# Loading and using an index list in two halves of its columns, with the folded weights' products moved among VectorE's later steps

## What was changed

`src` is loaded in two halves of each list's columns (1923 and 1924 of 3847), by six transfers in place of three, each half with a semaphore of its own. The load of the rows from 96 on still waits for GpSimd's fill of the padding. VectorE makes its four steps on `src` once for each half. ScalarE still waits for the whole of `src`. The body that adds the biases and takes the folded weights from PSUM becomes a function `fold(r)`: round 0 is called after the edge weights' maximum and the first form of `word_b`, round 1 after the last step on `word_a`. The waits for the turned weights (`gate_w`) and the biases move there with it.

```diff
@@ -306,8 +306,9 @@
         word_a, word_b = [planes[:, v, 0:EW].bitcast(I32) for v in range(2)]
         scratch = attr_room[:, 0:EW].bitcast(I32)
         placed = late[:, 0, 0:EW].bitcast(I32)
-        src_in = sem("src_in")
-        src_void = sem("src_void")
+        src_in = [sem(f"src_in{i}") for i in range(2)]
+        HALF_COLS = (slice(0, EW // 2), slice(EW // 2, EW))
+        assert EW // 2 < LAST
         beyond = taken_words[:, soon + EW:soon + EW + -(-EW // 2)].bitcast(BF16)[:, 0:EW]
         counted_at = soon + EW + -(-EW // 2)
         assert counted_at + NT + NB + C <= NB * 4 * FRONT
@@ -345,10 +346,15 @@
 
                     whole = (C - 1) * EW
                     edge_attr = attr.rearrange("e o -> (e o)")
-                    sp.dma_start(src_i[0:HELD, :], src[0:HELD * EW].rearrange("(w t) -> w t", w=HELD)).then_inc(src_in, 16)
-                    sp.wait_ge(src_void, 1)
-                    sp.dma_start(src_i[HELD:C - 1, :], src[HELD * EW:whole].rearrange("(w t) -> w t", t=EW)).then_inc(src_in, 16)
-                    sp.dma_start(src_i[C - 1:C, 0:LAST], src[whole:E].rearrange("(w t) -> w t", w=1)).then_inc(src_in, 16)
+                    for i, cols in enumerate(HALF_COLS):
+                        sp.dma_start(src_i[0:HELD, cols], src[0:HELD * EW].rearrange("(w t) -> w t", t=EW)[:, cols]).then_inc(src_in[i], 16)
+                        if i == 0:
+                            sp.wait_ge(padded, 2)
+                        sp.dma_start(src_i[HELD:C - 1, cols],
+                                     src[HELD * EW:whole].rearrange("(w t) -> w t", t=EW)[:, cols]).then_inc(src_in[i], 16)
+                        end = min(cols.stop, LAST)
+                        sp.dma_start(src_i[C - 1:C, cols.start:end],
+                                     src[whole + cols.start:whole + end].rearrange("(w t) -> w t", w=1)).then_inc(src_in[i], 16)
                     for to, edges, landed in ((attr_in, edge_attr, attrs_in), (dst_i[:, 0:EW], dst, edges_in)):
                         sp.dma_start(to[0:HELD, :], edges[0:HELD * EW].rearrange("(w t) -> w t", t=EW)).then_inc(landed, 16)
                         sp.dma_start(to[HELD:C - 1, :], edges[HELD * EW:whole].rearrange("(w t) -> w t", t=EW)).then_inc(landed, 16)
@@ -356,7 +362,8 @@
                         sp.dma_start(to[C - 1:C, LAST:EW],
                                      edges[E - (EW - LAST):E].rearrange("(w t) -> w t", w=1)).then_inc(landed, 16)
                         sp.dma_start(to[C:P, :], edges[0:(P - C) * EW].rearrange("(w t) -> w t", t=EW)).then_inc(landed, 16)
-                    sp.wait_ge(src_in, 48)
+                    for i in range(2):
+                        sp.wait_ge(src_in[i], 48)
                     sp.wait_ge(attrs_in, 80)
                     sp.wait_ge(edges_in, 80)
 
@@ -365,8 +372,8 @@
                 nc.gpsimd.memset(attr_room[:, (NT - 1) * H:NT * H], 0.0)
                 nc.gpsimd.memset(h[:, NT - 1, 0:H], 0.0).then_inc(padded, 1)
                 pool.wait_ge(padded, 1)
-                nc.gpsimd.memset(src_i[HELD:P, :], NP).then_inc(src_void, 1)
-                pool.wait_ge(src_void, 1)
+                nc.gpsimd.memset(src_i[HELD:P, :], NP).then_inc(padded, 1)
+                pool.wait_ge(padded, 2)
                 nc.gpsimd.iota(lane_no_i[:], pattern=[[0, 1]], base=0, channel_multiplier=1).then_inc(const, 1)
                 nc.gpsimd.iota(iota_i, pattern=[[1, P]], base=0, channel_multiplier=0).then_inc(const, 1)
                 nc.gpsimd.iota(tile_step_i[:], pattern=[[P, NT]], base=0, channel_multiplier=0).then_inc(const, 1)
@@ -418,7 +425,8 @@
                         act.dma_start(w_node[HA - 1:HA, r, 0:G], bih[r:r + 1, :]).then_inc(biases, 16)
                         act.dma_start(bias[HA - 1:HA, r, 0:2 * H], bhh[r:r + 1, 0:2 * H]).then_inc(biases, 16)
                         act.dma_start(bias[HA - 1:HA, r, 3 * H:4 * H], bhh[r:r + 1, 2 * H:G]).then_inc(biases, 16)
-                act.wait_ge(src_in, 48)
+                for i in range(2):
+                    act.wait_ge(src_in[i], 48)
                 act.wait_ge(below_ready, 1)
                 for m in range(EARLY // 2):
                     count_below(m)
@@ -445,24 +453,23 @@
                 nc.vector.memset(pad_rows[:], NOWHERE)
                 nc.vector.tensor_copy(iota_units[:], along(iota_i, 2))
                 nc.vector.tensor_copy(lane_no[:], lane_no_i[:]).then_inc(begun, 1)
-                dve.wait_ge(src_in, 48)
-                nc.vector.tensor_scalar(word_a, src_i[:], -1.0, float(TH - 1 + OFF), ALU.mult, ALU.add).then_inc(places_ready, 1)
-                step(nc.vector.tensor_scalar(scratch, src_i[:], float(TH), -2.0 ** 31, ALU.is_lt, ALU.mult))
-                dve.wait_ge(places_ready, 1)
-                nc.vector.scalar_tensor_tensor(out=word_b, in0=src_i[:], scalar=float(OFF - TH), in1=word_a,
-                                               op0=ALU.add, op1=ALU.max).then_inc(places_ready, 1)
-                dve.wait_ge(places_ready, 2)
-                nc.vector.scalar_tensor_tensor(out=placed, in0=word_b, scalar=31 - TOP, in1=scratch,
-                                               op0=ALU.logical_shift_left, op1=ALU.bitwise_or).then_inc(places_ready, 1)
+                for i, cols in enumerate(HALF_COLS):
+                    dve.wait_ge(src_in[i], 48)
+                    nc.vector.tensor_scalar(word_a[:, cols], src_i[:, cols], -1.0, float(TH - 1 + OFF), ALU.mult, ALU.add).then_inc(places_ready, 1)
+                    step(nc.vector.tensor_scalar(scratch[:, cols], src_i[:, cols], float(TH), -2.0 ** 31, ALU.is_lt, ALU.mult))
+                    dve.wait_ge(places_ready, 3 * i + 1)
+                    nc.vector.scalar_tensor_tensor(out=word_b[:, cols], in0=src_i[:, cols], scalar=float(OFF - TH), in1=word_a[:, cols],
+                                                   op0=ALU.add, op1=ALU.max).then_inc(places_ready, 1)
+                    dve.wait_ge(places_ready, 3 * i + 2)
+                    nc.vector.scalar_tensor_tensor(out=placed[:, cols], in0=word_b[:, cols], scalar=31 - TOP, in1=scratch[:, cols],
+                                                   op0=ALU.logical_shift_left, op1=ALU.bitwise_or).then_inc(places_ready, 1)
                 dve.wait_ge(inputs, N_INPUTS)
 
                 nc.vector.tensor_copy(wmsg_parts[:, :, 0:H], wmsg[:, :, 0:H]).then_inc(parts_ready, 1)
                 nc.vector.tensor_scalar(wmsg_parts[:, :, H:2 * H], wmsg[:, :, 0:H], 1.0 / LO, None,
                                         ALU.mult).then_inc(parts_ready, 1)
 
-                dve.wait_ge(gate_w, 3 * ROUNDS)
-                dve.wait_ge(biases, N_BIASES)
-                for r in range(ROUNDS):
+                def fold(r):
                     step(nc.vector.tensor_tensor(w_node[:, r, 0:4 * H], w_node[:, r, 0:4 * H], bias[:, r, :], ALU.add))
                     dve.wait_ge(folded, r + 1)
                     nc.vector.tensor_copy(w_sum[:, r, :], ps_a[:, 0:G]).then_inc(fold_used, 1)
@@ -472,7 +479,7 @@
                                             ALU.mult).then_inc(fold_used, 1)
 
                 dve.wait_ge(attrs_in, 80)
-                dve.wait_ge(places_ready, 3)
+                dve.wait_ge(places_ready, 6)
                 step(nc.vector.tensor_reduce(units[:, 0:1], attr_in, AX.X, ALU.max, apply_absolute_value=True))
                 step(nc.vector.tensor_scalar(units[:, 1:2].bitcast(I32), units[:, 0:1].bitcast(I32), 0x7F800000, None, ALU.bitwise_and))
                 step(nc.vector.tensor_scalar(units[:, 2:3].bitcast(I32), units[:, 1:2].bitcast(I32), -1.0, 254.0 * 2.0 ** 23, ALU.mult, ALU.add))
@@ -480,9 +487,14 @@
                 nc.vector.tensor_scalar(units[:, 0:1], units[:, 1:2], 2048.0, None, ALU.mult)
                 step(nc.vector.tensor_scalar(scratch, attr_in, units[:, 2:3], 2.0 ** 27, ALU.mult, ALU.mult))
                 step(nc.vector.tensor_scalar(word_b, scratch, 3, TOP + 1, ALU.logical_shift_left, ALU.logical_shift_right))
+                dve.wait_ge(gate_w, 3 * ROUNDS)
+                dve.wait_ge(biases, N_BIASES)
+                for r in range(ROUNDS - 1):
+                    fold(r)
                 nc.vector.tensor_tensor(word_b, word_b, placed, ALU.bitwise_or).then_inc(words_ready, 1)
                 nc.vector.scalar_tensor_tensor(out=word_a, in0=scratch, scalar=0x7FF, in1=placed,
                                                op0=ALU.bitwise_and, op1=ALU.bitwise_or).then_inc(words_ready, 1)
+                fold(ROUNDS - 1)
                 dve.wait_ge(words_ready, 2)
 
         prep_scope.close()
```

## The program it belongs to

```python
h = relu(layernorm(x)); h0 = h
for t in range(2):
    m_input  = concat([h[dst], h[src], edge_weight], axis=1)     # 129 per edge
    messages = m_input @ msg_W[t].T + msg_b[t]
    agg = segment_sum(messages, src, num_segments=12500)
    h = gru_cell(agg, h, Wih[t], bih[t], Whh[t], bhh[t])
return x + h
```

## The kernel as it stood

| | us |
|---|---|
| time, median of 3 runs (lowest to highest) | 2308.71 (2308.26 to 2317.59) |
| the profiled execution's own time | 2315.87 |
| its span | 2314.3 |
| VectorE busy | 2132.0 (92%) |
| ScalarE busy | 1896.1 (82%) |
| TensorE busy | 1511.9 (65%) |
| GpSimd busy | 734.8 (32%) |

### One profiled run, no edit

One profiled execution on the slowest core, in us unless ns is written; L12 is line 12 of the kernel. 1 busy time (PEld: TensorE's weight loads), 2 busy tenths in 40 slices (PEclk: granted clock), 3 DMA queues, 4 the chain that ended last, 5 costly groups with the idle time before them and its releaser, 6 DMA issues. The chain is left out here.

```text
span 2314.3 us, 120470 instructions
## 1 busy us (share of the span) xinstructions
PE 1511.9 (65%) x43734; PEld 1408.6 (61%) x43734; DVE 2132.0 (92%) x3390; ACT 1896.1 (82%) x4474; POOL 734.8 (32%) x1245
## 2 busy tenths in 40 slices
PE   0000000000024889999999999968999999999996
PEld 0000000000013889999999999858899999999995
DVE  6999999999967879999999999958999999999995
ACT  4678795664124879999999999958999999999996
POOL 1000000000085546666666666522122112222221
PEclk9999999999999999999999999989999999999998
DMA  5200000211133656667676777637666777777773
GB/s 100 56 0 0 0 0 17 64 22 22 53 93 84 215 183 231 225 225 233 225 231 225 229 229 231 221 109 242 222 239 241 238 240 240 238 239 242 240 241 113
DMA packets 165547, 376.03 MB, mean 162 GB/s; under 512 B 70854, under 2 KB 87404, under 8 KB 164792
## 3 DMA queue, kind: packets, MB, share of 16 engines
q1 hardware_dynamic: 114299, 191.07, 26.4%
q0 software_dynamic: 49456, 181.94, 24.0%
q10 hardware_dynamic: 1708, 1.97, 0.3%
HBM read 358.39 MB, written 16.17 MB: 162 GB/s over the span
## 5 line engine op out<-in xcount | busy, mean ns | idle before, releaser
L1387 ACT ACTIVATE rows<-ps_rows 128x512 f16<-128x512 f32 (+1 forms) x2744 | 1362.8, 610 | 64.4 <-PE ps_rows L1286 54.4
L1491 DVE TENSOR_TENSOR src<-iota_units,src_lane 128x2048 f16<-128x2048 f16 (+2 forms) x784 | 801.0, 1022 | 37.6 <-PE ps_sum L1306 19.3
L1308 PE MATMUL ps_sum<-rows,src 128*64 128x132 f16 x10192 | 556.4, 222 | 17.1 <-issue 9.1
L1286 PE MATMUL ps_rows<-rows_next,planes 128*64 128x128 f16 x10192 | 536.7, 219 | 36.5 <-DVE planes L1487 22.9
L1286 PE MATMUL ps_rows<-rows_now,planes 128*64 128x128 f16 x10192 | 545.4, 219 | 20.9 <-ACT rows L1387 9.0
L1306 PE MATMUL ps_sum<-src,rows 128*64 128x128 f16 x10192 | 543.3, 221 | 6.1 <-issue 2.1
L1487 DVE TENSOR_SCALAR planes<-planes,lane_no 128x2048 f16<-128x2048 f16 (+2 forms) x784 | 514.2, 656 | 11.4 <-DMA planes<-lanes_dram 11.1
L804 PE MATMUL ps_src<-ident,late 104*64 104x104 f32 x98 | 19.9, 380 | 641.5 <-DVE late L1039 622.9
L1286 PEld LDWEIGHTS ps_rows<-rows_now,planes 128*64 128x64 f16 x10192 | 411.9, 110 | 42.6 <-ACT rows L1387 16.6
L1286 PEld LDWEIGHTS ps_rows<-rows_next,planes 128*64 128x64 f16 x10192 | 398.2, 109 | 58.8 <-DVE planes L1487 23.5
L1308 PEld LDWEIGHTS ps_sum<-rows,src 128*64 128x64 f16 x10192 | 397.1, 110 | 25.3 <-ACT rows L1387 17.9
(11 more groups left out here) (213 smaller groups left out, 2187.4 us busy)
## 6 DMA issues: line engine op xcount, KB each, us to landing
planes<-lanes_dram POOLq DMA_DIRECT2D x196, 512.0 KB, 4.4
planes<-lanes_dram SPq DMA_DIRECT2D x194, 512.0 KB, 4.5
planes<-lanes_dram POOLq DMA_DIRECT2D x98, 448.0 KB, 4.7
planes<-lanes_dram SPq DMA_DIRECT2D x97, 448.0 KB, 4.6
planes<-lanes_dram POOLq DMA_DIRECT2D x98, 192.0 KB, 3.8
planes<-lanes_dram SPq DMA_DIRECT2D x97, 192.0 KB, 3.7
rows_now<-parts_dram SPq DMA_DIRECT2D x104, 32.0 KB, 1.7
rows_next<-parts_dram SPq DMA_DIRECT2D x104, 32.0 KB, 3.9
```

The costliest lines, as they stand in the source:

```text
L1286: last = nc.tensor.matmul(ps_rows[(u + NU * b) % 4][half * SLOTS:(half + 1) * SLOTS, k * 2 * H:(k + 1) * 2 * H], dst1[q][:, (c - 2 * QUART ...
L1308: last = nc.tensor.matmul(ps_sum[b][at, 0:width], hot[:, at], row, start=(j == 0), stop=(j == J - 1))
L1387: nc.scalar.activation(rows_of_unit(u, b)[:, :, 0:2 * H], cut(ps_rows[(u + NU * b) % 4][:])[:, 0:n, :], ACT.Copy).then_inc(rows_ready, 1)
L1491: nc.vector.tensor_tensor(src1[q][:], iota_units[:].rearrange("p (o l) k -> p o l k", o=1) .broadcast_to([P, pairs_now, P, 2]), src_lane[: ...
```

## On the chip

Change in run time: -0.29%.

| | kernel before | changed kernel |
|---|---|---|
| time, median of 20 runs | 2308.68 us | 2303.61 us |
| span of the profiled execution | 2314.3 us | 2302.2 us |
| end of the first block (start of GpSimd's next instruction) | 55.72 us | 45.78 us |
| end of the sort (start of the store of the sorted words) | 658.71 us | 649.08 us |
| VectorE busy | 2132.0 us (92%) | 2131.6 us (93%) |

The ratio is 0.9971, with a 95% interval of 0.9961 to 0.998: faster by 6.7 us (4.6 to 9.0, the ratio's ends times 2308.68). One of the changed kernel's 20 runs took 3685.81 us; it counts in the median of the table but not in the ratio, and no trace here explains it. The ratio is that of the mean times of the other runs, within 0.0001; the two medians alone lie 5.1 us apart. The gain is clear of zero and inside the 0.5% bound. VectorE does the same work; what changed is how long it stands still.

What follows compares the result with a forecast made beforehand. The prediction took VectorE's own chain, with its waits, as the bound: 7.9 us from the move plus 1.7 us from the halves, less about 0.2 us, gave 9.4 us off 2308.68 us, so 2299 us, range 2294 to 2306.

Steps and rivals of the forecast that it cites:

- 7.9 us for moving the folded weights' products: First block, VectorE: maximum and words up to the OR go first, removing waits of 6.4 us (biases) and 1.5 us (TensorE).
- 1.7 us for the halves of `src`: First block: VectorE starts earlier, but the next step waits for weights seen at 25.1 us, against 26.8 us today.
- 0.2 us off for extra instructions: First block: four more instructions and their hand-overs give back about 0.2 us.
- further 1 to 2 us for weights that come sooner: First block: smaller packets of src may let the weights through sooner, worth another 1 to 2 us at most.
- transfers that come later: First block: the second half of src or the edge weights may land later and take as much as 1 to 2 us.
- some 4 us earlier on `src`: Start of VectorE's work on src: earlier than 14 us by some 4 us, estimated from half the 7.2 us wait.
- The prediction's remark that the edge weights may land later: First block: the second half of src or the edge weights may land later, taking as much as 1 to 2 us.
- A microsecond won reaches the end whole: From first block to kernel's end: VectorE is nine tenths or more busy through the sort and later stages need its words.

## Looking back

### Why the prediction was right

The forecast was 2299 us with a range of 2294 to 2306, from a sum of 9.4 us, and most likely within 0.5%. Measured were 2303.61 us and a gain of 6.7 us (4.6 to 9.0), and 8.8 us (5.1 to 12.3) when both kernels were run again. The sum had 7.9 us for moving the folded weights' products, 1.7 us for the halves of `src`, and 0.2 us off for extra instructions. The prediction's further 1 to 2 us for weights that come sooner, or transfers that come later, rested on no row.

**The main cause.** VectorE stood still in the first block, ahead of a sort in which it hardly rests, and the move of the folded weights' products behind the edge weights' maximum took away two of its waits: 6.4 us for bias rows and 1.5 us for TensorE's second products. With the move alone, and `src` loaded whole, the first block ended at 46.59 us in place of 55.72 and the kernel was 8.3 us faster (5.1 to 11.6). One of the 9.1 us at the block's end was a `src` that landed sooner in that trace. The forecast said 7.9 us for this part; 8.1 are left.

**The halves: the size was about right, the reason was not.** The prediction let VectorE start some 4 us earlier on `src` and cut this down to 1.7 us, because the next step waits for weights that TensorE had seen at 25.1 us. The earlier start was 5.8 us (8.42 against 14.25 us), and the weights were there at 13.1 us. What stopped VectorE was another transfer: the edge weights landed at 25.2 us, and it waited 3.4 us for them. That both stood at 25 us is chance. The prediction's remark that the edge weights may land later named the right transfer, but gave it no place in the sum. The extra instructions cost 0.5 us and not 0.2: the steps on `src` took 13.08 us in place of 12.55.

With both parts the block ends at 45.78 and 46.53 us in two traces, with the move alone at 46.59. As they stand, the halves add 0.1 to 0.8 us to the move. But `src` landed at 13.25 us in the trace of the move alone; had it landed as late as in the two traces of the kernel before (14.25 and 13.54 us), they would add 1.8 and 0.4 us, an estimate. So their worth is about 1 us, known to within 1 us, against 1.5 in the sum. When both large `src` transfers were put ahead of the wait for GpSimd's fill, VectorE started 4.5 us later and the block still ended at 46.77 us. What shows the limit is the kernel with the edge weights in halves too: VectorE waited 0.2 and 0.7 us for them, and its block ended at 43.01 and 44.06 us.

**The two parts don't add up.** The halves alone, without the move, ended the block at 51.86 us and were worth 4.4 us (1.6 to 7.2). By the prediction's reasoning that would have been nothing, since the biases landed at 33.5 us whatever VectorE did. With `src` in halves they had landed sooner, and VectorE waited for ScalarE's copies of the turned weights until 28.4 us. So the parts bring 4.4 and 8.3 us in the time, and 3.4 and 8.7 at the block's end, but both together 6.7 or 8.8 in the time and 9.1 at the block's end: each of them shortens the same standstill.

**A microsecond won reaches the end whole.** This was assumed from a VectorE that is nine tenths busy or more through the sort, and it holds. In all traces the store of the sorted words comes 602.9 to 603.4 us after the block's end. Repeating a step of the first block 5 and 20 times moved its end to 57.22 and 91.30 us, and the time by +2.8 and +35.2 us against the kernel before: of the 34.1 us between the two, 32.4 are in the time (33.2 by the medians). For a shift of less than 10 us only the traces show it, up to the sort's end.

**Where the other 2 to 3 us of the sum went.** The later stages took no longer in the changed kernel: from the sort's end to the end of the span its two traces take 1653.1 and 1649.8 us, those of the kernel before 1655.6 and 1650.4. The block ends 9.1 us sooner (means of two traces each), and the first interval, up to 9.0 us, just misses that; the second holds it. Over all traces this last stretch, the same in every kernel, takes 1649.5 to 1659.6 us. Against this scatter a gain of 9 us is measured as anything from 5 to 12. That the smaller value of the first comparison has no cause beyond this scatter fits all runs, but is not proven.

Measured and shown together (the block's end of the kernel before taken as 55.3 us, the mean of 55.72 and 54.89; the change in time is the ratio less 1, times the median of the kernel before on the same chip):

| kernel | block's end, us | change of the end | change in time (95%) |
|---|---|---|---|
| halves alone | 51.86 | -3.4 | -4.4 (-7.2 to -1.6) |
| move alone | 46.59 | -8.7 | -8.3 (-11.6 to -5.1) |
| changed kernel, first | 45.78 | -9.5 | -6.7 (-9.0 to -4.6) |
| changed kernel, second | 46.53 | -8.8 | -8.8 (-12.3 to -5.1) |
| with edge weights in halves, first | 43.01 | -12.3 | -10.9 (-14.8 to -7.2) |
| the same, second | 44.06 | -11.2 | -9.9 (-13.6 to -6.2) |
| with edge weights and GpSimd's fill in halves | 43.92 | -11.4 | -11.6 (-15.9 to -7.2) |
| changed kernel, 5 repeats | 57.22 | +1.9 | +2.8 (-0.2 to +5.8) |
| changed kernel, 20 repeats | 91.30 | +36.0 | +35.2 (+31.0 to +39.3) |

The kernels with the edge weights in halves have the lowest ratios to the kernel before, 0.9953 and 0.9957, and 0.995 with the fill in halves too; their intervals overlap with that of the changed kernel (0.9947 to 0.9978 in its second comparison), so only the block's end shows them to be ahead.

### What to carry to other kernels

A wait is worth taking away by moving behind it work that does not need what it waits for; look first for that, since it costs no transfer. Starting an engine sooner by loading in pieces pays only up to the landing of the next thing it needs, so list all landings of the stretch ahead, not only the wait that is being cut. And where the rest of the kernel scatters by 10 us, measure a gain of that size at a landmark in the trace, such as a block's end, and check once, with a made delay, that a shift of the landmark reaches the end.

### What was not expected of the hardware

When small and large transfers were asked for together, the small ones did not pass evenly between the large. In the kernel before the large transfer of `src` (1442.6 KB in 96 rows) was asked for at 1.03 us on SyncE's queue and the first weights at 1.04 us on ScalarE's. Up to 8 us SyncE's queue moved 95 packets of a row each, nearly the whole of that transfer, and only 15 of the weights' 1132 packets moved; from 8 to 12 us 1092 of them did. With `src` in halves and a pause until 4.65 us behind the first, 912 moved from 4 to 8 us; with the halves back to back, 156, and 137 of these from 5 to 6 us, when the first half was nearly through (91 of its 96 packets by 5 us).

The Trainium skill, "DMA: Bandwidth & Descriptors", section "Queues, rings and completion order", says that each DMA engine takes turns between the queues that it has work for, and drains a whole packet of one queue, typically 9 to 17 descriptors, before it switches.
The order in which transfers are asked for also decides landings far behind: in the kernel with the edge weights in halves the last weight rows reached TensorE at 12.8 us; with GpSimd's fill cut in halves too, so that the pause behind the first half ended at 3.04 us in place of 4.65, at 21.8 us. Nothing but a wait of 0.5 us hung on it here.
